# Second attention layer: value products as three fp32r terms, their parts made by ScalarE and GpSimd

### What is the reference?

```python
B, L, D = x.shape                      # 8, 256, 128
H = ln1_w.shape[-1]                    # 8 heads
_x = _ln(x, ln0_w, ln0_b, -1)
q = jnp.exp(jnp.clip(_x @ qw + qb, -10.0, 10.0)).reshape(B, L, -1, H)
k = jnp.exp(jnp.clip(_x @ kw + kb, -10.0, 10.0)).reshape(B, L, -1, H)
v = (x @ vw + vb).reshape(B, L, D, H)
kv = jnp.cumsum(jnp.einsum('blah,bldh->bladh', k, v), axis=1)
qkv = jnp.einsum('blah,bladh->bldh', q, kv)
den = jnp.einsum('blah,blah->blh', q, jnp.cumsum(k, axis=1))[..., None, :]
y = x[..., None] + _ln(qkv / den, ln1_w, ln1_b, (-2, -1))
y = y.reshape(B, L, D * H)
h1 = jax.nn.relu(y @ w1 + b1)
return jax.nn.relu(h1 @ w2 + b2) + x
```

### What was edited?

The rows `x1T` and the weights `vw` are split into a rounded fp32r part and a remainder. The weights are split once: ScalarE rounds, GpSimd subtracts, and the remainder takes the place of the whole weights in SBUF. The rows are split in each turn: ScalarE gets the stage `high_x` between `features` and `exps`, GpSimd the stage `low_x` between `norm_route` and `send`. Each fp32 matmul of the values becomes three fp32r matmuls into the same PSUM bank, of the same 512 columns; the third of the first product waits for the remainder of the rows.

```diff
@@ -238,7 +238,10 @@
         ln1 = sb("ln1", [P, 2, H1])
         qkw = sb("qkw", [P, 2, G1, P])
         qkb = sb("qkb", [P, 2, G1])
-        vw = sb("vw", [P, H1, D])
+        vw_hi = sb("vw_hi", [P, H1, D], F32R)
+        with ExitStack() as whole:
+            vw = whole.enter_context(nc.sbuf_tensor("vw", [P, H1, D], F32))
+        vw_lo = sb("vw_lo", [P, H1, D], F32R)
         vb_bc = sb("vb_bc", [P, H1, D])
         with ExitStack() as whole:
             w1 = whole.enter_context(nc.sbuf_tensor("w1", [P, H1, F1], F32))
@@ -339,6 +342,8 @@
         x1 = sb1("x1", [P, 2, ST, D])
         n0 = sb1("n0", [P, ST, D])
         x1T = sb1("x1T", [P, 2, L])
+        x1_hi = sb1("x1_hi", [P, 2, L], F32R)
+        x1_lo = sb1("x1_lo", [P, 2, L], F32R)
         x0T = sb1("x0T", [P, L])
         exp_q = sb1("exp_q", [P, G1, L])
         exp_k = sb1("exp_k", [P, G1, L])
@@ -427,6 +432,9 @@
         scattered2 = [sem("scattered2_0"), sem("scattered2_1")]
         l1_const = sem("l1_const")
         w1_split = sem("w1_split")
+        vw_split = sem("vw_split")
+        XP_ACT = steps("xp_act", ["hi"])
+        XP_POOL = steps("xp_pool", ["lo"])
         ld_wf = sem("ld_wf")
         ld_wgu = sem("ld_wgu")
         WG_ACT = steps("wg_act", ["hi"])
@@ -539,7 +547,7 @@
         @block.gpsimd
         def _(pool):
             for s in (PG_POOL, PA_POOL, PR_POOL, PF_POOL, EX_POOL, QA_POOL, QB_POOL, QC_POOL, QR_POOL, QF_POOL,
-                      WG_POOL):
+                      WG_POOL, XP_POOL):
                 s.start(pool)
             pool.memset(ident[:], 0.0).then_inc(pool_const, 1)
             pool.memset(zeros[:], 0.0).then_inc(pool_const, 1)
@@ -621,7 +629,7 @@
         @block.scalar
         def _(act):
             for s in (PA_ACT, PB_ACT, PR_ACT, EX_UA, EX_TA, QA_ACT, QB_ACT, QC_ACT, QR_ACT, FU_ACT,
-                      FH_ACT, FT_ACT, WG_ACT):
+                      FH_ACT, FT_ACT, WG_ACT, XP_ACT):
                 s.start(act)
             act.wait_ge(dve_const, 2)
             act.activation(first_use[:], one[:], ACT.Exp)
@@ -1192,6 +1200,8 @@
 
             skewed(act, [(up, 1), (high, 0)], E)
 
+            act.wait_ge(ld_w1, N_W1)
+            act.activation(vw_hi[:], vw[:], ACT.Identity).then_inc(vw_split, 1)
             act.wait_ge(*EX_W.at(E - 1, "w1 lo"))
             act.activation(w1_hi[:], w1[:], ACT.Identity).then_inc(w1_split, 1)
 
@@ -1341,6 +1351,8 @@
 
 
             pool.memset(v1[:, :, :, :, D:], 1.0).then_inc(l1_const, 1)
+            pool.wait_ge(vw_split, 1)
+            pool.tensor_tensor(vw_lo[:], vw[:], vw_hi[:].bitcast(F32), ALU.subtract).then_inc(vw_split, 1)
             pool.wait_ge(zeroed2, N_ZERO2)
 
             def masks(b, p, u):
@@ -1357,11 +1369,17 @@
                 pool.tensor_tensor(wgu_lo[:, e], wgu[:, e], wgu_hi[:, e].bitcast(F32), ALU.subtract)\
                     .then_inc(*WG_POOL.step("lo"))
 
+            def low_x(b, p, u):
+                pool.wait_ge(*XP_ACT.at(b, "hi"))
+                pool.tensor_tensor(x1_lo[:, p], x1T[:, p], x1_hi[:, p].bitcast(F32), ALU.subtract)\
+                    .then_inc(*XP_POOL.step("lo"))
+
             first_norm, second_norm = norm_keys(""), norm_keys("n ")
             skewed(pool, [(masks, 1), (rows_of, 4), (first_norm, 0), (split, 2), (low((0, 1)), 2), (norm_outputs, 1),
                           (residual, 0), (second_norm, 0), (low((2,)), 2), (low((3,)), 2), (norm_route, 3),
-                          (send, 4), (chosen_of, 3), (sent, 4)], B,
-                    opening=[(first_norm, 0), (residual, 0), (second_norm, 0), (masks, 1), (norm_outputs, 1)])
+                          (low_x, 0), (send, 4), (chosen_of, 3), (sent, 4)], B,
+                    opening=[(first_norm, 0), (residual, 0), (second_norm, 0), (masks, 1), (norm_outputs, 1),
+                             (low_x, 0)])
 
         @block.vector
         def _(dve):
@@ -1534,6 +1552,10 @@
 
             act.activation(first_use[:], one[:], ACT.Exp)
 
+            def high_x(b, p, u):
+                act.wait_ge(*QA_DVE.at(b, "x1T"))
+                act.activation(x1_hi[:, p], x1T[:, p], ACT.Identity).then_inc(*XP_ACT.step("hi"))
+
             def exps(b, p, u):
                 act.wait_ge(*QA_DVE.at(b - 1, "q1"))
                 for x, dst, name, bank in ((1, exp_k, "k", 2), (0, exp_q, "q", 1)):
@@ -1586,7 +1608,7 @@
                    .then_inc(*WG_ACT.step("hi"))
 
             skewed(act, [(scores(0), 1), (values(1), 1), (scores(1), 1), (split, 2), (high((0, 1)), 2), (high((2,)), 2),
-                         (high((3,)), 2), (features, 2), (exps, 0), (values(0), 0), (weights, 3)], B)
+                         (high((3,)), 2), (features, 2), (high_x, 0), (exps, 0), (values(0), 0), (weights, 3)], B)
 
         @block.tensor
         def _(pe):
@@ -1615,13 +1637,20 @@
             def values(s):
                 def part(b, p, u):
                     if s == 0:
-                        pe.wait_ge(*QA_DVE.at(b, "x1T"))
+                        pe.wait_ge(vw_split, 2)
+                        pe.wait_ge(*XP_ACT.at(b, "hi"))
                     for n in (2 * s, 2 * s + 1):
                         half = n % 2
+                        w_hi, w_lo = (w[:, 4 * half:4 * half + 4].rearrange("p h d -> p (h d)")
+                                      for w in (vw_hi, vw_lo))
+                        x_hi, x_lo = (x[:, p, s * P:(s + 1) * P] for x in (x1_hi, x1_lo))
                         pe.wait_ge(*QA_ACT.at(b, ("k1", "q1", "v0", "v1")[n]))
-                        pe.matmul(ps[:, 2 - n % 2], x1T[:, p, s * P:(s + 1) * P],
-                                  vw[:, 4 * half:4 * half + 4].rearrange("p h d -> p (h d)"), start=True,
-                                  stop=True).then_inc(*QA_PE.step(f"v{n}"))
+                        pe.matmul(ps[:, 2 - n % 2], x_hi, w_hi, start=True, stop=False)
+                        pe.matmul(ps[:, 2 - n % 2], x_hi, w_lo, start=False, stop=False)
+                        if n == 0:
+                            pe.wait_ge(*XP_POOL.at(b, "lo"))
+                        pe.matmul(ps[:, 2 - n % 2], x_lo, w_hi, start=False, stop=True)\
+                          .then_inc(*QA_PE.step(f"v{n}"))
                 return part
 
             def scores(g):
```

### What did one profiled run look like?

The page is one execution under the profiler, slowest core; times in us unless marked ns, Lnnn a source line. Parts: engine busy times, 40 slices in busy tenths (PEclk is TensorE's granted clock), DMA queues, the critical chain, the costliest instruction groups (busy, mean ns, idle before and its releaser), DMA issues.

```text
span 703.4 us, 12998 instructions
## 1 busy us (share of the span) xinstructions
PE 541.1 (77%) x3928; PEld 456.1 (65%) x3929; DVE 433.1 (62%) x1371; ACT 243.9 (35%) x517; POOL 335.9 (48%) x519
## 2 busy tenths in 40 slices
PE   1678787778613999955879999999999976179980
PEld 1455564556413999953667989788797965068870
DVE  4667668776441555335695979889796834335653
ACT  0345543445312444602314241523424121135540
POOL 6203544553451455533143555575757565516661
PEclk9888868887655999956999999999999987579995
DMA  1653436600002224010000000100000100013216
GB/s 39 256 202 100 129 124 281 264 23 17 16 16 70 60 68 166 26 52 23 1 16 1 16 16 2 32 12 4 15 0 17 61 16 15 31 50 84 84 55 179
DMA packets 33625, 46.42 MB, mean 66 GB/s; under 512 B 6422, under 2 KB 27805, under 8 KB 30896
## 3 DMA queue, kind: packets, MB, share of 16 engines
q1 hardware_dynamic: 28464, 36.43, 15.7%
q0 software_dynamic: 5120, 9.47, 4.1%
HBM read 22.62 MB, written 24.36 MB: 67 GB/s over the span
## 4 chain that ended last, share of the span: by engine, by line
PE 40%; DVE 22%; issue 16%; POOL 11%; ACT 4%; DMA 4%; SPq 1%; POOLq 1%; DVEq 0%; ACTq 0%
PE ps L1158 5%; DVE o L1446 4%; PE ps L1686 4%; DVE mx L851 3%; PE ps L1001 3%; POOL xe L670 3%; PE ps L1611 2%; PE ps L1691 2%; PE ps L1882 2%; PE ps L1622 2%; POOL y_lo L1296 2%; DMA emb<-in_embed,ids_s 2%; DVE stats_o L1454 2%; PE ps L1171 2%; DVE yT L1475 2%
## 5 line engine op out<-in xcount | busy, mean ns | idle before, releaser
L670 POOL DMA_INDIRECT xe<-xs,slot_u x64 | 64.9, 1014 | 21.0 <-issue 17.3
L1686 PE MATMUL ps<-y_hi,w_hi 128*128 128x256 f32 x256 | 64.7, 291 | 5.9 <-ACT y_hi L1566 5.9
L1255 POOL DMA_INDIRECT y<-ye,dst_u x40 | 40.2, 1005 | 53.1 <-issue 26.9
L1296 POOL TENSOR_TENSOR y_lo<-yT,y_hi 128x512 fp32r<-128x512 f32 x32 | 41.7, 1314 | 49.3 <-ACT y_hi L1566 49.2
L1686 PE MATMUL ps<-y_hi,w_lo 128*128 128x256 f32 x256 | 61.5, 279 | 0.0
L1566 ACT ACTIVATE y_hi<-yT 128x512 fp32r<-128x512 f32 x32 | 20.2, 632 | 113.3 <-DVE yT L1475 113.3
L1733 POOL DMA_INDIRECT y<-yo,dst_u x40 | 38.8, 971 | 37.1 <-DVE dst_u L1796 29.9
L1001 PE MATMUL ps<-xT,w_rep 128*128 128x256 f32 x128 | 47.0, 529 | 10.9 <-DVE xT L822 10.5
L943 ACT ACTIVATE hi_t<-ps,bias_lo,lo_rows 128x256 fp32r<-128x256 f32 x64 | 31.9, 561 | 66.2 <-PE ps L1001 66.0
L1686 PEld LDWEIGHTS ps<-y_hi,w_hi 128*128 128x128 f32 x256 | 48.2, 188 | 8.3 <-ACT y_hi L1566 5.2
L1686 PEld LDWEIGHTS ps<-y_hi,w_lo 128*128 128x128 f32 x256 | 48.1, 188 | 0.0
(11 more groups left out here) (263 smaller groups left out, 1442.7 us busy)
## 6 DMA issues: line engine op xcount, KB each, us to landing
xe<-zeros SPq DMA_DIRECT2D x10, 1024.0 KB, 3.9
xe<-xe SPq DMA_DIRECT2D x8, 325.0 KB, 3.2
xt<-xe SPq DMA_DIRECT2D x40, 65.0 KB, 1.8
y<-zeros SPq DMA_DIRECT2D x2, 1024.0 KB, 3.9
w1e<-in_w1e SPq DMA_DIRECT2D x2, 1024.0 KB, 5.0
w2e<-in_w2e SPq DMA_DIRECT2D x2, 1024.0 KB, 5.1
w<-in_w SPq DMA_DIRECT2D x2, 1024.0 KB, 5.4
wgu<-in_wgu SPq DMA_DIRECT2D x2, 1024.0 KB, 6.4
```

The lines of the kernel that those rows point to most:

```text
L670: pool.indirect_dma_start(out=rows, out_offset=bass.IndirectOffsetOnAxis(ap=slot_u[:, p, s, k:k + 1], axis=0), in_=xs[:, p, s, k], in_offs ...
L1255: pool.indirect_dma_start(out=y1, out_offset=bass.IndirectOffsetOnAxis(ap=dst_u[:, p, j:j + 1], axis=0), in_=ye[:, p, j], in_offset=None, ...
L1296: pool.tensor_tensor(y_lo[:, 2 * m:2 * m + 2], yT[:, 2 * m:2 * m + 2], y_hi[:, 2 * m:2 * m + 2].bitcast(F32), ALU.subtract).then_inc(*QC_P ...
L1686: pe.matmul(ps[:, 3 + n, 0:L], w[:, hd, n * P:(n + 1) * P], y_hi[:, hd], start=(hd == 0 and w is not w1_lo), stop=False)
```

### How long did it take before?

| what | value |
|---|---|
| time, median of 3 runs (range) | 706.33 us (704.64 to 707.05) |
| the profiled execution: time / span | 705.12 us / 703.4 us |
| busy TensorE, VectorE, ScalarE, GpSimd (whole span) | 77%, 62%, 35%, 48% |
| one turn, 471 to 502 us: busy PE, DVE, ACT, POOL | 29.82, 25.94, 10.20, 19.64 us of 31.00 |
| granted clock of TensorE in that turn | 1.00 |
| ScalarE makes `y_hi`, 128x512 (L1566), mean | 632 ns |
| GpSimd makes `y_lo`, 128x512 (L1296), mean | 1314 ns |

### What happened to the run time?

Change in run time: +3.0%.

The changed kernel takes 728.62 us (median, 725.09 to 730.21) where the kernel before takes 706.69 us (704.64 to 708.58): a ratio of 1.030, 95% interval 1.025 to 1.035. The loss is 22 us; the prediction was 710.5 us, with a range of 704 to 715 us. The profiled executions have spans of 728.4 and 703.4 us. In the rounds of the experiments the kernel before took 708.11 us (703.01 to 716.50, 13 runs); the ratios of the experiments are to its runs there.

What follows compares the result with a forecast made beforehand. Each layer-1 turn was taken as bound by a closed chain through TensorE, VectorE's list and GpSimd's remainders. Gains of 1.2 us and losses of 6 us were summed to about 4.5 us slower: 710.5 us, range 704 to 715 us.

Steps and rivals of the forecast that it cites:

- The late mask: GpSimd's scatters stand behind the remainder, so the first mask comes at 481.5 us where it was 478.65 us; turns 4 to 7 only.
- The cost of it: Outputs wait for that mask: VectorE's first output about 482.3 us, not 481.01; 1.3 to 1.6 us a turn, 6 us in four.
- The split of the weights: Splitting the weights falls into a stretch where ScalarE is idle and costs nothing.
- The gain: First pair of value products on TensorE 0.45 us shorter; after ScalarE's rounding about 0.1 to 0.2 us a turn is left.
- the second pair's saving: After the first scores VectorE is busy with its own list, so the second pair's shorter products gain nothing.
- The sum: 8 turns gain 0.15 us each, 1.2 us; 4 turns lose 1.5 us each, 6 us: about 4.5 us slower.
- The strongest way to the other side: VectorE's slack absorbs the late mask, both pairs keep 0.45 us, 8 turns gain 0.9 us: 699 us; over 0.3% faster, 0.13.

### Why was the prediction right about the direction and wrong about the size?

**The main cause** is one stage on GpSimd, the remainder of the rows, put ahead of the scatters in a list that is worked in order. It needs ScalarE's rounding, which comes after the features, so GpSimd stands idle for 2.68 us, and the scatters, the expert choice and the first mask of the next scores move back with it: the mask starts 9.2 us after the keys where it was 6.4 us. TensorE waits for the mask, its granted clock falls from 1.00 to 0.50 in the wait, and the outputs start late and slow: the four turns in which this happens grew by 16.8 us of the 25.0 us between the two profiled spans. With this stage and the third term left out the kernel took 705.91 us, level with the kernel before (ratio 0.998, interval 0.995 to 1.002); with only the rounding and the remainder added to the kernel before, unread, it took 725.33 us.

**The late mask: right, in the turn read here to a tenth of a microsecond.** The prediction followed GpSimd's list and set the first mask 2.85 us late. The rows show 2.84 us (477.38 - 470.98 = 6.40 us after the keys before, 493.52 - 484.28 = 9.24 us after). In the other three of the four turns the delay is 4.2, 2.6 and 2.8 us; in the first of them the mask also waits 0.93 us for a scatter to land, which the prediction did not count. It also said rightly that only the four turns with both scatters and the remainder pay for this.

**The cost of it: the step that failed.** The prediction took 1.3 to 1.6 us a turn, as the delay of VectorE's first output, with TensorE's outputs following at full speed: 6 us in four turns. The stretch of these four turns, from the scores of turn 5 to the end of the loop, grew from 162.10 to 178.88 us: 16.8 us, 4.2 us a turn. What failed is the full speed: the clock was left out of the sum. In the wait TensorE had almost nothing to do, and the granted clock of the next stretch was 0.50, that is 1.2 GHz in place of 2.4; the first eight passes of the outputs took 2.09 us and not 1.14. With the wait filled by twelve matmuls a turn the mask was as late in three of the four turns and 1.4 us less late in one, the clock stayed at 1.00, and the stretch grew by 8.1 us, 2.0 us a turn. So about half of the loss there is the wait and about half, some 7 to 9 us, the clock. VectorE's rows agree, the first from the changed kernel, the second from the one with the wait filled:

```profile
496.53 0.18 DVE L1460 RECIPROCAL r_den<-ps 128x3 f32<-128x3 f32 x1 [2.75 <-PE ps L1687]
```

```profile
490.10 0.18 DVE L1460 RECIPROCAL r_den<-ps 128x3 f32<-128x3 f32 x1 [2.05 <-PE ps L1694]
```

VectorE takes the first output 10.03 us after the keys before (481.01 - 470.98), 11.58 us with the wait filled (490.10 - 478.52) and 12.25 us in the changed kernel (496.53 - 484.28). At the full clock it is thus 1.55 us late, as forecast; at the lower one it is 2.22 us late, and the outputs behind it add to that: `yT`, behind the last of them, starts 15.4, 17.4 and 18.8 us after the keys.

In all four turns the changed kernel's outputs start at a lowered clock (0.50, 0.50, 0.50 and 0.65 in their first 2 us). Why a wait lowers it is not settled by its length: with fp32 products, and the mask 9.0 to 10.0 us after the keys as here, the clock stayed at 1.00 in three of the four turns. The drop agrees with what the Trainium skill, "TensorE: Matmul & The Clock Gate", section "What's actually happening", says: the slow clock is the default, and activity releases it. Its section "HAM oscillation — how this bites in real kernels" describes waits between bursts of matmuls that let every burst start slow; the timeline here shows the same with a wait for GpSimd.

**Not counted: turn 1.** The opening has an order of its own, in which the remainder comes behind the norm of the outputs. The third term then waits 4.75 us on TensorE, and the chain of waits runs through the remainder and this term:

```profile
356.46 0.69 POOL L1315 TENSOR_TENSOR rstd_o<-rstd_o,half_neg 128x2 f32<-128x2 f32 x1
357.12 0.72 POOL L1374 TENSOR_TENSOR x_lo<-x1T,x_hi 128x256 fp32r<-128x256 f32 x1
...
357.89 0.76 PE L1652 MATMUL ps<-vw_hi,x_lo 128*128 128x512 f32 x1 [4.75 <-POOL x_lo L1374]
```

These are lines of GpSimd's and TensorE's timelines of the changed kernel. From the end of that norm to the next masked scores it is 4.51 us (357.15 to 361.66 us) where it was 2.53 us. Turn 1 took 22.80 us and not 20.26 us; with the remainder left out it took 20.89 us. The clock moves this turn too: with the remainder made but read by nothing it took 22.21 us, its first outputs at 0.50 for longer than before and its keys 1.5 us later.

**The split of the weights: wrong.** The prediction found room on ScalarE and called the split free. The cost was on GpSimd and VectorE. Timeline of the changed kernel ahead of the loop:

```profile
313.08 4.41 DVE L1255 TENSOR_TENSOR w_lo<-w,w_hi 128x4096 fp32r<-128x4096 f32 x1
313.18 6.51 POOL L1355 TENSOR_TENSOR vw_lo<-vw,vw_hi 128x1024 fp32r<-128x1024 f32 x1
317.41 2.56 DVE L1391 TENSOR_TENSOR yy<-yy 128x256 f32<-128x256 f32 x1
320.01 0.42 DVE L1393 TENSOR_TENSOR h<-yy,h 128x256 f32<-128x256 f32 x1
```

GpSimd's subtraction takes 6.51 us and ends at 319.69 us, 2.2 us behind VectorE's. VectorE's first add ends 0.3 us after it: 2.56 us, where the add of the same shape right behind it takes 0.42 us. VectorE's own subtraction is not slowed: it took 4.42 us before. With the scatters put ahead of the remainder in GpSimd's list and nothing else changed, GpSimd's subtraction of the weights happened to start first, and the roles are swapped (timeline of that kernel):

```profile
309.73 2.34 POOL L1355 TENSOR_TENSOR vw_lo<-vw,vw_hi 128x1024 fp32r<-128x1024 f32 x1
309.77 6.57 DVE L1255 TENSOR_TENSOR w_lo<-w,w_hi 128x4096 fp32r<-128x4096 f32 x1
```

So the two ran, by these times, one after the other and not side by side, and VectorE lost some 2.1 us either way. The stretch takes 25.86 us and not 23.95 us, 25.91 us with the scatters first, and 23.96 us in the kernel without the split of the weights. The Trainium skill, "GPSIMD Engine Reference", section "8. Key points", says that GpSimd shares its SBUF interfaces with VectorE and that the two contend when VectorE has two SBUF inputs; the rows agree.

**The gain: small, as forecast.** Six fp32r terms of 512 columns were to save 0.45 us on the first pair of products, and ScalarE's rounding ahead of the exponentials was to take back most of it, leaving 0.1 to 0.2 us a turn. In the turn read here the first scores start 3.83 us after the keys (484.28 to 488.11 us) and not 4.11 us (470.98 to 475.09 us): 0.28 us earlier, with a rounding of 0.43 us. That the second pair's saving goes nowhere was right as well, but not for the reason given, VectorE's list: VectorE masked the second scores 7.99 us after the keys, before 8.89 us, and the outputs then waited for GpSimd's mask.

**The sum.** The terms of the prediction, 1.2 us gained and 6 us lost, make 4.8 us and 711.1 us; it said 4.5 us and 710.5 us. This slip is small beside the clock.

**The strongest way to the other side**, slack in VectorE's list that takes up the late mask, for 699 us, did not come: VectorE's `yT` started 18.78 us after the keys, not 15.41 us.

### What carries over to other kernels?

An engine with a fixed order pays for a new stage by where the stage's input becomes ready, not by the stage's length: 0.73 us of work held GpSimd for 2.68 us of waiting and moved the scatters, the expert choice and the masks behind it. Before putting a stage into such a list, write down when its input comes and who waits for whatever stands behind it. And when a wait of some microseconds falls on TensorE, price the matmuls behind it at the lower clock too: in the four turns here that doubled the loss.

### What did the runs show of the hardware that was not expected?

Matmuls that compute nothing of use made the kernel faster: twelve a turn in TensorE's wait took the time from 728.62 to 718.97 us, since the granted clock then stayed at 1.00. And a subtraction of 128x1024 on GpSimd and one of 128x4096 on VectorE, each with both inputs in SBUF, ran one after the other by their times: the one that started first took 2.34 us (GpSimd) or 4.41 us (VectorE), the other 6.57 or 6.51 us.
